# Zero products on TensorE at the seams of seven stages of a gated cross-attention and expert block

**Trace summary.** The page is one execution under the profiler, slowest core; times in us unless marked ns, Lnnn a source line. Parts: engine busy times, 40 slices in busy tenths (PEclk is TensorE's granted clock), DMA queues, the critical chain, the costliest instruction groups (busy, mean ns, idle before and its releaser), DMA issues. The chain is left out here.

```text
span 2484.6 us, 46624 instructions
## 1 busy us (share of the span) xinstructions
PE 2172.1 (87%) x13540; PEld 1873.8 (75%) x13540; DVE 1856.9 (75%) x3416; ACT 1536.8 (62%) x2731; POOL 416.7 (17%) x465
## 2 busy tenths in 40 slices
PE   7599899899996767999999999978879989992787
PEld 6488687687785657999999999966667777772665
DVE  5799899899996566667767767734377778873887
ACT  3399799798894326666666666633368778872121
POOL 1230030300001002100010110023023333333200
PEclk9799999999998878999999999988889999995888
DMA  7621222212114746657656666636555544525100
GB/s 248 227 73 39 68 72 56 65 40 63 43 39 127 254 162 223 243 204 248 244 200 241 234 214 231 240 103 213 204 136 130 123 121 119 132 64 190 51 9 17
DMA packets 228494, 354.70 MB, mean 143 GB/s; under 512 B 79110, under 2 KB 137242, under 8 KB 228300
## 3 DMA queue, kind: packets, MB, share of 16 engines
q1 hardware_dynamic: 211388, 311.10, 39.3%
q0 software_dynamic: 9232, 28.83, 3.5%
q10 hardware_dynamic: 7680, 12.59, 2.1%
HBM read 271.47 MB, written 76.62 MB: 140 GB/s over the span
## 5 line engine op out<-in xcount | busy, mean ns | idle before, releaser
L1002 DVE TENSOR_TENSOR a_pt_lo<-a_t,a_pt_hi 128x512 fp32r<-128x512 f32 x768 | 501.8, 685 | 102.2 <-ACT a_pt_hi L896 82.8
L896 ACT ACTIVATE a_pt_hi<-a_t 128x512 fp32r<-128x512 f32 x768 | 432.1, 598 | 134.7 <-PE a_t L816 81.2
L816 PE MATMUL a_t<-a_ident,a_p 128*128 128x128 f32 x3072 | 433.1, 280 | 31.7 <-DVE a_pt_lo L1002 30.5
L889 ACT ACTIVATE a_p<-a_s,a_nmax 128x1024 f32<-128x1024 f32 x384 | 428.6, 1116 | 44.0 <-DVE a_nmax L994 34.0
L816 PEld LDWEIGHTS a_t<-a_ident,a_p 128*128 128x128 f32 x3072 | 359.8, 142 | 119.7 <-DVE a_pt_lo L1002 47.8
L1938 DVE TENSOR_TENSOR e_w_lo<-e_raw,e_w_hi 128x1024 fp32r<-128x1024 f32 x276 | 325.0, 1227 | 36.4 <-ACT e_w_hi L1833 36.1
L829 PE MATMUL a_o<-a_pt_hi,a_vz 128*128 128x512 f32 x768 | 340.6, 444 | 10.4 <-issue 8.2
L994 DVE CUSTOM_DVE_ANT_0 a_s<-a_s,a_bias 128x1024 f32<-128x1024 f32 x256 | 312.9, 1223 | 5.1 <-PE a_s L805 3.6
L805 PE MATMUL a_s<-a_ks,a_qs 128*128 128x512 f32 x768 | 271.1, 408 | 43.8 <-DMA a_ks<-k0s 20.6
L830 PE MATMUL a_o<-a_pt_lo,a_vz 128*128 128x512 f32 x768 | 305.2, 397 | 0.0
L1833 ACT ACTIVATE e_w_hi<-e_raw 128x1024 fp32r<-128x1024 f32 x276 | 276.4, 1085 | 27.7 <-DMA e_raw<-in_L_ffn_W_dram 14.4
(11 more groups left out here) (380 smaller groups left out, 4197.7 us busy)
## 6 DMA issues: line engine op xcount, KB each, us to landing
e_raw<-in_L_ffn_W_dram SPq DMA_DIRECT2D x276, 512.0 KB, 5.6
a_ks<-k1s SPq DMA_DIRECT2D x64, 256.0 KB
a_ks<-k0s SPq DMA_DIRECT2D x192, 64.0 KB
k1s<-r_k_hi SPq DMA_DIRECT2D x8, 1024.0 KB, 4.3
k1s<-r_k_lo SPq DMA_DIRECT2D x8, 1024.0 KB, 7.3
v1s<-g_v_st SPq DMA_DIRECT2D x8, 1024.0 KB, 5.1
a_qs<-q1s SPq DMA_DIRECT2D x64, 128.0 KB
a_kl<-k1s SPq DMA_DIRECT2D x32, 256.0 KB
```

Source lines behind the costliest of these rows:

```text
L816: ins = pe.transpose(t_ps[t % 2][:, u * P:(u + 1) * P], p[j % NP][:, u, t * P:(t + 1) * P], ident[:])
L889: act.activation(p[j % NP][:, t, :], s_ps[t % 2][:], ACT.Exp, bias=nmax[:, jb, t:t + 1], scale=-1.0, accum_out=sums[:, jb, t:t + 1]).then_ ...
L896: act.activation(pt_hi[t % NB4][:], t_ps[t % 2][:], ACT.Copy).then_inc(hi_moved.sem, 1)
L1002: dve.tensor_tensor(pt_lo[t % NB4][:], t_ps[t % 2][:], pt_hi[t % NB4][:].bitcast(F32), ALU.subtract).then_inc(lo_moved.sem, 1)
```

**Old kernel.**

| | before |
|---|---|
| device time, median of 3 (lowest to highest) | 2481.31 us (2477.48 to 2483.58) |
| the profiled execution's own time | 2486.6 us |
| its span in the profile | 2484.6 us |
| TensorE matmul busy | 2172.1 us, 87%, 13540 instructions |
| VectorE busy | 1856.9 us, 75% |
| ScalarE busy | 1536.8 us, 62% |
| GpSimd busy | 416.7 us, 17% |
| mean granted TensorE clock | 0.931 of full |

**Reference program.**

```python
x = x + tanh(g_xattn[0]) * xattn0(layernorm(x), ctx, ctx, mask, ...)   # 16 heads of 16
x = x + tanh(g_ffn[0])   * moe0(layernorm(x), ...)      # 8 experts, top 2, 256-1024-1024-256, gelu
x = x + tanh(g_xattn[1]) * xattn1(layernorm(x), ctx, mask, ...)        # 8 heads of 64, null key, layernorms
x = x + tanh(g_ffn[1])   * moe1(x, ...)                 # argmax of 256 logits % 8 picks the expert

def moe0(x, expert_tokens, W1, b1, W2, b2, W3, b3):
    scores = einsum('bnd,ed->bne', x, expert_tokens)
    _, topk_idx = top_k(scores, 2)
    for i in range(8):
        w = mean(topk_idx == i, axis=-1, keepdims=True)
        outputs = outputs + w * (gelu(gelu(x @ W1[i] + b1[i]) @ W2[i] + b2[i]) @ W3[i] + b3[i])

def xattn(q, k, v, mask, ...):      # per head
    attn = softmax(where(mask == 0, -inf, (q @ wq + bq) @ (k @ wk + bk).T * scale))
    return (attn @ (v @ wv + bv)) @ wo + bo
```

**Modification.** A new function multiplies a tile of zeros (128x128 by 128x512, float32r) a fixed number of times into a PSUM bank whose next real writer overwrites it. The tile is allocated before the first stage and filled by GpSimd there. The function is called at the starts of both attentions, routing, experts and gather, and at places inside context, routing and gather. In one routing function the order of two waits is exchanged. No other instruction is changed.

```diff
--- before.py
+++ after.py
@@ -178,8 +178,17 @@
 LATER = {}
 
 
+def busy(pe, out, n):
+
+    zeros = LATER["zeros"]
+    for _ in range(n):
+        pe.matmul(out, zeros[:, 0:P], zeros[:], start=True, stop=True, skip_group_check=True)
+
+
 def stage_context(nc, ctx, wk, bk, wv, bv, wkv, mask0, mask1, x, wq, bq, k0s, v0s, k1s, v1s, bias0, bias1, q0s):
     LATER.update(ctx=ctx, wkv=wkv, mask0=mask0, k1s=k1s, v1s=v1s)
+    hold = LATER["hold"] = ExitStack()
+    zeros = LATER["zeros"] = hold.enter_context(nc.sbuf_tensor("zeros", [P, NT], F32R))
     with Space(nc, "c") as sp:
         W = 2 * D
         w_raw = sp.sb("w_raw", [P, KC, W])
@@ -232,6 +241,7 @@
             make_identity(pool, sp, ident, made)
             pool.memset(eps[:], EPS).then_inc(made, 1)
             load_rows(1)
+            pool.memset(zeros[:].bitcast(F32), 0.0).then_inc(made, 1)
             for b in range(B):
                 pool.dma_start(xq[b][:], x[b].rearrange("(s p) d -> p s d", p=P)).then_inc(x_loaded[b], 16)
                 for u in (2 * b + 2, 2 * b + 3):
@@ -294,6 +304,9 @@
 
             def keys(u):
                 i = u % 2
+                if u == 1:
+                    pe.wait_ge(made, 4)
+                    busy(pe, k_ps[1][0][:], 12)
                 pe.wait_ge(t_ready, KC * (3 * (u // 2) + i + 1))
                 if u == 0:
                     pe.wait_ge(w_ready, KC)
@@ -860,7 +873,10 @@
                 if t % 2 == 0 and (j or t >= 2):
                     weigh(b, j, t - 2)
 
+            busy(pe, o_ps[:], 28 if null else 40)
             for tile in range(6):
+                if tile >= 2:
+                    busy(pe, o_ps[:], 4)
                 scores(0, tile)
             run(pe, slot)
             for t in range(KT - 3, KT):
@@ -1291,6 +1307,9 @@
             def keys(u):
                 if u == 0:
                     pe.wait_ge(wk_ready, KC)
+                if u and u % 2 == 0:
+                    pe.wait_ge(u_lo, UN * u + KC - RB + 1)
+                    busy(pe, ring[(UN * u + KC) % RB][:], 8)
                 pe.wait_ge(u_lo, UN * u + KC)
                 for j in range(KB):
                     n = UN * u + KC + j
@@ -1300,9 +1319,10 @@
                              ).then_inc(u_full, 1)
 
             def project(b):
-                pe.wait_ge(o_ready, b + 1)
                 if b:
                     pe.wait_ge(x1_ready, b)
+                    busy(pe, bank[0][:].rearrange("p a n -> p (a n)"), 8)
+                pe.wait_ge(o_ready, b + 1)
                 for s in range(QT):
                     ins = product3(pe, bank[s // 2][:, s % 2, :],
                                    [((ot_hi[:, c, s * P:(s + 1) * P], ot_lo[:, c, s * P:(s + 1) * P]),
@@ -1326,8 +1346,11 @@
                                         start=(c == 0), stop=(c == KC - 1))
                 ins.then_inc(scored, 1)
 
+            first_bank = bank[0][:].rearrange("p a n -> p (a n)")
+            busy(pe, first_bank, 12)
             pe.wait_ge(made, 5)
             turn_context(0)
+            busy(pe, first_bank, 16)
             pe.wait_ge(w_ready, KC)
             project(0)
             pe.wait_ge(loaded, 16 * 5)
@@ -1357,6 +1380,8 @@
             flat = both[:].rearrange("p t e -> p (t e)")
             pe.matmul(tot_ps, ones[:], flat, start=True, stop=True)
             pe.matmul(rank_ps, tri[:], flat, start=True, stop=True).then_inc(counted, 1)
+            pe.wait_ge(x1_ready, B)
+            busy(pe, bank[0][:].rearrange("p a n -> p (a n)"), 36)
             for n in range(TOP * NB):
                 if n % 4 == 0:
                     pe.wait_ge(marked, n // 4 + 1)
@@ -1814,7 +1839,10 @@
                 third_layer(r, k)
                 second_layer(nr, nk, 0)
 
+            first_bank = l1_ps[0][:].rearrange("p a n -> p (a n)")
+            busy(pe, first_bank, 24)
             turn_rows(0, 0)
+            busy(pe, first_bank, 8)
             first_layer(0, 0)
             second_layer(0, 0, 0)
             with pe.Fori(0, ROUNDS) as r:
@@ -2191,12 +2219,16 @@
                                         start=False, stop=(c == QC - 1))
                 ins.then_inc(n_scored, 1)
 
+            busy(pe, q_ps[0][:], 9)
             pe.wait_ge(made, 3)
             turn_context(0)
+            busy(pe, q_ps[0][:], 8)
             pe.wait_ge(wv_ready, KC)
             values(0)
             turn_context(1)
+            busy(pe, q_ps[0][:], 4)
             values(1)
+            busy(pe, q_ps[0][:], 8)
             pe.wait_ge(w_ready, KC)
             pe.wait_ge(nk_ready, 4)
             turn(0)
```

**Predicted.** Routing was taken as a chain through TensorE at half clock. Routing -12, first attention -1.5, second attention -2, context -1.5, experts +1 and gather +2 sum to -14, so 2481.3 becomes about 2467 us, between 2456 and 2480.

**Outcome.** Faster: a run takes 0.56% less time than it did.

| | before | after |
|---|---|---|
| device time, median of 5 (lowest to highest) | 2479.85 us (2477.48 to 2483.58) | 2468.25 us (2458.12 to 2471.63) |
| ratio after to before, 95% interval | | 0.9944 (0.9925 to 0.9963) |
| the profiled execution's own time | 2486.6 us | 2458.12 us |
| its span | 2484.6 us | 2455.9 us |
| mean granted TensorE clock | 0.931 | 0.959 |

The ratio puts the gain at 0.56%; the medians lie 11.6 us apart, which is 0.47% and inside the same interval.

The account below looks back on a forecast made before the run.

Parts of the forecast that it names:

- routing loses time by the low clock: Routing: of the stages touched, only it spends much of its time in a chain through TensorE at half clock; 12 us gained.
- a product of 128x512 at 0.43 us low and 0.23 us high: Routing: 5 us held 23 matmuls at clock 1.00 and 13 at 0.50, giving these times per product.
- the slow microseconds lie on the path: Routing: TensorE's clock falls after waits of 2.86 and 2.89 us on VectorE, which in turn waits for TensorE's products.
- eight zero products fit in each wait: Routing: eight zero products take 1.9 us at full clock and fit into each wait of TensorE on VectorE.
- a way to a slower kernel, 2491 us: Routing waits shrink, zeros (6 x 1.9 us) stand on the path, four seams overrun 3 to 4 us; slower by over 0.3%: 0.06.
- each of three batches in routing loses 3.5 us of slow products: Routing: the zero products remove about 3.5 us of slowness per batch, three times.
- the stage's first projection gains 2 us more: Start of routing: the first projection gains some 2 us, part of the 12 us in routing.
- context -1.5: Context stage: the zero products make it 1.5 us shorter.
- first attention -1.5: Start of first attention: 40 zero products cost 2.5 us and return about 4 from the tiles behind: -1.5 us.
- second attention -2: Second attention: the zero products make it 2 us shorter.
- experts +1: Start of experts: 24 products from a cold clock take some 7.5 us, but weight splits bound that start: +1 us.
- gather +2: Gather: no zeros fill the 3.58 us wait, and eight behind it stand on the path: +2 us after the values' gain.

**Why the prediction was right, and where its steps missed.**

The forecast was 2467 us (2456 to 2480), a fall of 14 us from 2481.3; measured were 2468.25 us and a ratio of 0.9944, 11.6 us under the kernel before.

The main cause: in routing, TensorE and VectorE pass the work on in one chain, and TensorE's clock fell in the waits. Eight zero products of 128x512 in each of six such waits keep the granted clock at 1.00 (2.4 GHz) where it averaged 0.83 to 0.88, that is, where part of each stretch ran at the lower level of 1.2 GHz. With those 48 products alone the kernel took 2468.94 us, ratio 0.9934 (0.9917 to 0.9950), and with zeros everywhere but in routing 2482.46 us, ratio 0.9995 (0.9977 to 1.0012).

**That routing loses time by the low clock: right.** Zeros only 8 columns wide, with the same order, number and waits of instructions, left the clock at 0.83 and 0.88 and the stretch between projections at 29.5 and 28.2 us, against 25.7 and 25.2 us with the full ones. In the kernel before, the level was low behind each of the six waits of 2.4 to 2.9 us for a low part from VectorE, at once or within 1.4 us, and a product of 128x512 then showed 0.63 us busy and not 0.39. The Trainium skill, page "TensorE: Matmul & The Clock Gate", section "What's actually happening", names two states of this clock, 1.2 and 2.4 GHz; the trace agrees, with 0.50 and 1.00 in uniform stretches and the means between them only where a stretch held both. The same page of the Trainium skill, section "Loop structure matters more than you think", says that copying a result out on VectorE leaves the clock up where the next products follow at once; in this kernel they did not follow at once, and a wait of 2.86 us on VectorE was followed by key products at 1.2 GHz.

The forecast took a product of 128x512 at 0.43 us low and 0.23 us high. The trace shows these from start to start, but not by the division that was named: 5 us held 13 and 23 products, counting those cut by the edges, which would give 0.38 and 0.22 us.

**That the slow microseconds lie on the path: right.** In the first stretch between projections the key block shrank from 7.4 to 5.9 us and the projection from 4.4 to 3.1 us, 2.9 us together, and the stretch itself shrank by 3.0 us. VectorE's part in it did not change (16.6 us busy in both), and neither did the pauses between real products (2.4 to 2.9 us in both).

**That eight zero products fit in each wait: right.** They took 2 us and left 1.0 us of waiting in four of the waits and 0.6 us in two. With sixteen the idle time was gone and the stretches were 1.0 and 1.5 us longer at the same clock 1.00; that kernel took 2475.72 us, ratio 0.9960 (0.9943 to 0.9978). The prediction named a way to a slower kernel, 2491 us: the waits shrink as TensorE gets faster, the zeros stand on the path, and they overrun at the seams. The waits did not shrink. Nor is 2491 us the sum of its terms: 11.4 us of zeros and 12 to 16 us of overruns, less the 12 us gained, give 2493 to 2497 us.

**That each of three batches in routing loses 3.5 us of slow products: about right.** The two stretches between the three later projections became shorter by 3.1 and 4.2 us, and the part behind the last of them by 2.8 us, ten in all against 10.5.

**That the stage's first projection gains 2 us more: wrong.** It stood in the sum as a term of its own and was worth nothing, because the work behind that projection waits for a transfer. From the start of the stage to the second projection the kernel after took 27.0 us and the one before 26.5. In this profile the zeros ended 2.16 us before VectorE's low part came, and the first products took 0.41 us each, the low level's time. But a high clock did not help either. In two other kernels, one with zero products in routing alone and one with all of them but eight in the gather stage, the first projection ran at clock 1.00 from start to end, in 3.1 us and not 5.5; TensorE then waited 1.6 and 1.8 us for bias rows to land, and the second projection came 25.8 and 27.5 us into the stage, against 25.8 to 26.5 us in the five traces without full zeros there. The 36 zero products near the end of routing show no gain as well: from the two products that stand ahead of them to the end of the stage it took 26.5 us before and after.

In seven traces routing took 151.7 to 152.4 us without full zeros (three kernels) and 139.6 to 142.2 us with eight per call in the loop (four): 10.8 us between the means and not 12.

**The five small terms, context -1.5, first attention -1.5, second attention -2, experts +1 and gather +2: small as forecast, partly seen.** Context fell by 2.7 us between the means with and without zeros, and the second attention by 2.2 us with some overlap. In the first attention the forecast was that forty zero products delay the scores by 2.5 us and that the tiles behind them return 4. They ran for 10.9 us, as forecast (its start at 103.4 us and 11 us make 114.4 and not the 114.7 us that it names). The scores came 15.4 to 16.0 us into the stage with them and 13.0 to 13.7 us without, and the first weighing of values 28.0 to 28.6 us against 28.6 to 29.3: between the means a delay of 2.4 us and a return of 3.0. The stage itself took 678.7 to 683.6 us with zeros and 680.2 to 684.7 without, so no gain is shown. In the experts the first layer started 1.1 us later in the stage, as forecast, and nothing of it can be seen in stage times that vary by 7 us. In gather the eight zeros ahead of the normalised rows hold these back by 1.8 us, but the loss doesn't show either: without them the stage took 137.7 us, between the 134.8 and 140.1 us that it took with them. The sum of the small terms was near enough to nothing; that they cancel one by one isn't shown.

**What stays open.** The kernel with zeros 8 columns wide measured 0.9982 (0.9966 to 0.9998), though its routing stage was as long as before. No stage accounts for it. The kernel with the 48 products alone gained at least 12.4 us by its interval, and its routing stage was 10.2 us shorter than in the profile before; where the rest comes from is not known. And the kernel with zeros everywhere but in routing leaves room for a gain of up to 0.23%, so the small terms are not shown to be nothing.

**What to carry to other kernels.**

Look for a stage whose granted clock is well under 1 while TensorE waits 2 to 3 us at a time for another engine and its products lie on the path: filler products in those waits shorten the real ones. At the seams between stages they gave no gain that the whole time shows, and held back the first real product by 1 to 2.4 us. Size the filler by the wait on the timeline, so that it ends before the real product is released: 8 products that ended 0.6 to 1.1 us before it gained 0.66%, and 16 that overran by 0.6 to 1.1 us gained 0.40%. No number between was run. Before counting a faster product as a gain, see what the work behind it waits for: in two kernels the first projection of routing became 2.4 us shorter, and a wait for a transfer behind it took that back. Judge effects of this size by medians and by stage times of several kernels that share untouched stages, since the two single profiles lay 28.7 us apart where the medians lay 11.6 us apart.

**What the runs showed of the hardware that was not expected.**

The length of a pause alone doesn't decide whether the clock falls. After 16 zeros at clock 1.00 a pause of 2.16 us was followed by products at the low level, and in the stretch with narrow zeros one of 2.08 us was. In a kernel that differs only by eight zero products much later, at the same place and behind the same 16 zeros, the pause was 2.11 us, and all 24 products behind it ran at full clock. The granted clock over the 16 zeros and over the projection behind the pause of 2.16 us, in the kernel after:

```profile
779.90:783.80 3.90, 3.86 (x18) 2.85 (x16) 2.81 (x4) 1.85 (x4) 2.79 (x2) 1.00 0.84 265
785.90:790.50 4.60, 4.56 (x24) 4.37 (x24) 1.22 (x4) 0.00 (x0) 0.00 (x0) 0.64 1.09 358
```

and over the projection behind the pause of 2.11 us, in the other kernel:

```profile
790.10:793.40 3.30, 3.12 (x24) 2.92 (x24) 1.21 (x4) 0.00 (x0) 0.00 (x0) 1.00 1.07 369
```

A pause of 2.05 us in the gather stage of the kernel after was also followed by 12 products in 3.09 us, all at full clock. Pauses of 0.55 to 1.08 us in the routing loop, 24 of them in the four kernels with eight zeros per call, were never followed by a lower clock.

The experts, gather and first attention stages varied more than expected between executions of nearly the same code: 723.7 to 731.0, 133.0 to 140.1 and 678.7 to 684.7 us.
